# A four-layer graph network: layer 3's diagonal parts turned into y's banks, five rows of partial sums per row block, and the first row block alone

## The edit

The plan of partial sums has other lengths and, from row block 14, five steps instead of seven. The copies of partial sums stand between the two halves of a row block's conversion. The first row block's degrees, `g` and products are made alone instead of with the second. In layer 3 the diagonal parts, now kept unmixed, are transposed into the two banks 4 and 5, which otherwise hold the projected `y`, and VectorE adds them to the four sums.

```diff
-BURST = 7
-LENGTHS = (8, 10, 12, 14, 14, 14, 20, 21, 28, 28)
+BURSTS = (7, 5)
+LENGTHS = (8, 10, 12, 14, 12, 15, 15, 15, 20, 15)
...
-        there = 2 * (j // 2) + 2
+        there = 2 * (j // 2) + 2 if j > 0 else 1
...
-        while len(steps) < BURST and u < len(units) and at < min(units[u][2], there):
+        while len(steps) < BURSTS[j >= T // 2 - 2] and u < len(units) and at < min(units[u][2], there):
...
-                    copied_behind[min(j + 3, T - 1)].append(u)
+                    (copied_behind[j + 3] if j + 3 < T else copied_last).append(u)
+
+        def weighed(j):
+
+            return j + 1 if j < 2 else j // 2 + 2
...
             for i in range(T // 2):
-                pe.wait_ge(g0_made, i + 1)
-                if i + 1 < T // 2:
-                    transpose_h(i + 1)
+                if i > 0:
+                    pe.wait_ge(g0_made, weighed(2 * i + 1))
+                    if i + 1 < T // 2:
+                        transpose_h(i + 1)
                 for b in range(2):
                     j = 2 * i + b
+                    if i == 0:
+                        pe.wait_ge(g0_made, weighed(j))
+                        if b == 1:
+                            transpose_h(1)
...
+                if layer == 3 and s == 0:
+                    pe.wait_ge(diag_taken, 2 * i + 2)
...
-                if ends and layer == 3 and k in DIAG_OF:
-                    pe.wait_ge(diag_part_in[i], 16)
-                    for q in range(CT):
-                        done = nc.tensor.matmul(bank[BANK_OF[k]][:, q * P:(q + 1) * P], diag_part(i, k)[:, q, :], ident[:, :],
-                                                start=False, stop=(q == CT - 1), skip_group_check=(k == 6))
                 if ends:
                     done.then_inc(product_done, 1)
+
+            def turn_diag(i, half):
+
+                pe.wait_ge(diag_part_in[i], 16)
+                if half == 1:
+                    pe.wait_ge(y_read, 3 * NCH + 2 * i)
+                else:
+                    pe.wait_ge(diag_taken, 2 * i + 1)
+                for k in range(KT):
+                    for q in range(CT):
+                        done = nc.tensor.transpose(bank[4 + k][:, q * P:(q + 1) * P],
+                                                   diag_parts[:, i, half, q, k * P:(k + 1) * P], ident[:, :])
+                done.then_inc(diag_turned, 1)
...
+                        if layer == 3:
+                            turn_diag(i, 1)
                     for k in left:
+                        if layer == 3 and k == 5:
+                            turn_diag(i, 0)
...
+                            if layer == 3 and k == 3:
+                                turn_diag(i, 1)
...
             for j in range(T):
-                convert(j)
-                if j == 0:
-                    copy_hT(0)
+                convert(j, 0)
                 for u in copied_behind[j]:
...
-                if j % 2 == 0 and j > 0:
+                    copy_partial(u)
+                convert(j, 1)
+                if j % 2 == 0:
                     copy_hT(j // 2)
+            for u in copied_last:
+                copy_partial(u)
...
+                if g_ >= 2 * NC and (s, k) == (1, 0):
+                    act.wait_ge(diag_taken, 2 * (g_ - 2 * NC) + 2)
...
             for i in range(T // 2):
                 lower_pair(i)
+                if i == 0:
+                    weigh(0, 1)
                 if i + 1 < T // 2:
                     norm_pair(i + 1)
-                weigh_pair(i)
+                weigh(2 * i + 1, 1 if i == 0 else 2)
...
-                    to = to.rearrange("p q (s m) -> p q s m", s=2)
-                    by = diag_scale[:, :, at:at + CT].rearrange("p s (q a) -> p q s a", a=1).to_broadcast([P, CT, 2, P])
+                    by = diag_scale[:, at:at + CT].rearrange("p (q a) -> p q a", a=1).to_broadcast([P, CT, C])
                     last = V.tensor_tensor(to, to, by, ALU.mult)
-                after(last)
-                after(V.tensor_tensor(g_low[:, :, P:C], g_low[:, :, P:C], g_low[:, :, 0:P], ALU.subtract))
-                V.tensor_tensor(g_low[:, :, P:C], g_low[:, :, P:C], g_top[:, :, P:C], ALU.subtract).then_inc(diag_part_made, 1)
+                last.then_inc(diag_part_made, 1)
+
+            def add_diag(i, half):
+                dve.wait_ge(diag_turned, 2 * i + (1 if half else 2))
+                g_ = step_of(3, i)
+                if half:
+                    dve.wait_ge(sum_made, summed(g_, 1))
+                    dve.wait_ge(sum_copied, 3 * g_ + 2)
+                    V.tensor_tensor(sum_11[:, :], sum_11[:, :], bank[4][:, :], ALU.add)
+                    V.tensor_tensor(sum_12[:, :], sum_12[:, :], bank[5][:, :], ALU.subtract).then_inc(diag_taken, 1)
+                else:
+                    dve.wait_ge(sum_made, summed(g_, 4))
+                    V.tensor_tensor(sum_21[:, :], sum_21[:, :], bank[4][:, :], ALU.add)
+                    V.tensor_tensor(sum_22[:, :], sum_22[:, :], bank[5][:, :], ALU.add).then_inc(diag_taken, 1)
...
                     add_sum(g_, sum_11, 7, sum_21, ALU.subtract)
                     if layer == 1:
                         conv(i, 5)
+                    if layer == 3:
+                        add_diag(i, 1)
...
+                    if layer == 3:
+                        dve.wait_ge(diag_taken, 2 * i + 1)
                     add_sum(g_, sum_11, 1, sum_11, ALU.add)
                     add_sum(g_, sum_22, 2, sum_22, ALU.subtract, swap=True)
+                    if layer == 3:
+                        add_diag(i, 0)
```

More of the change, by code:

```diff
@@ L196, in build @@
         diag_both = part(5 * CW, 2 * CW)
[L197 to L202, removed]
+        diag_parts = field[:, 2 * REGION:3 * REGION].bitcast(F32).rearrange("p (i t q c) -> p i t q c", i=NC, t=2, q=CT)
         ident = sb("ident", [P, P], F32)
@@ L208, in build @@
         deg = sb("deg", [P, T], F32)
-        diag_scale = sb("diag_scale", [P, 2, T], F32)
+        diag_scale = sb("diag_scale", [P, T], F32)
         dinv1 = sb("dinv1", [P, T], F32)
@@ L306, in build @@
         slab_patched = sem("slab_patched")
+        diag_turned = sem("diag_turned")
+        diag_taken = sem("diag_taken")
         diag_part_made = sem("diag_part_made")
@@ L340, in partials_up_to @@
             return sum(1 for uch, _, _ in units if uch <= ch)
-        copied_behind = {j: [] for j in range(T)}
+        copied_behind, copied_last = {j: [] for j in range(T)}, []
         for j, steps in enumerate(bursts):
@@ L442, in load_diag_part @@
                 sp.wait_ge(diag_part_stored[i], 16)
-                sp.dma_start(diag_parts[:, i], diag_dram[i]).then_inc(diag_part_in[i], 16)
+                sp.dma_start(diag_parts[:, i].rearrange("p t q c -> p (t q c)"), diag_dram[i]).then_inc(diag_part_in[i], 16)
             spill_raw(0)
@@ L511, in rsqrt_var, with rsqrt_deg @@
                 pool.tensor_tensor(root[:, 2:4], radicand[:, 2:4], power[:, 2:4], ALU.pow).then_inc(pair_root_made, 1)
-            def rsqrt_deg(i):
-                pool.wait_ge(deg_pair_made, i + 1)
-                pool.tensor_tensor(root[:, 0:2], radicand[:, 0:2], power[:, 0:2], ALU.pow).then_inc(deg_root_made, 1)
+            def rsqrt_deg(j):
+                pool.wait_ge(deg_pair_made, weighed(j))
+                used = slice(j, j + 1) if j < 2 else slice(0, 2)
+                pool.tensor_tensor(root[:, used], radicand[:, used], power[:, used], ALU.pow).then_inc(deg_root_made, 1)
             rsqrt_var(0)
             for j in range(T):
-                if j % 2 == 0 and j // 2 + 1 < T // 2:
+                if j > 0 and j % 2 == 0 and j // 2 + 1 < T // 2:
                     rsqrt_var(j // 2 + 1)
@@ L524, in _ @@
                 pool.tensor_tensor(at, at, ident2[:, :], ALU.subtract, saturate=False).then_inc(diag_added, 1)
-                if j % 2:
-                    rsqrt_deg(j // 2)
+                if j < 2 or j % 2:
+                    rsqrt_deg(j)
+                if j == 0:
+                    rsqrt_var(1)
                 if j == T - 1:
@@ L529, in _ @@
                     pool.tensor_tensor(dinv[:, :], deg[:, :], power[:, 0:T], ALU.pow).then_inc(dinv_made, 1)
-                for u in copied_behind[j]:
+                for u in copied_behind[j] + (copied_last if j == T - 1 else []):
                     pool.wait_ge(partial_copied, u + 1)
@@ L692, in _ @@
                     partial_burst(j, bursts[j])
-                    if b == 0 and i + 1 < T // 2:
+                    if b == (i == 0) and i + 1 < T // 2:
                         input_product(i + 1)
@@ L809, in product @@
                                                 start=(begins and at == places[0] and h == 0 and k != 6),
-                                                stop=(ends and at == places[-1] and h == 1 and (layer < 3 or k not in DIAG_OF)),
+                                                stop=(ends and at == places[-1] and h == 1),
                                                 skip_group_check=(k == 6))
```

(63 more changed lines are left out.)

## The computation

```python
deg = jnp.maximum((adj != 0).astype(jnp.float32).sum(-1), 1.0)
h = jnp.maximum(_layernorm(x, axis=-1), 0.0)
x = x + _L0_gnn_ref(h, adj, L0_gnn_weightr, L0_gnn_weightd, L0_gnn_bias)
...
h = jnp.maximum(_layernorm(x, axis=-1), 0.0)
x = x + _L3_gnn_ref(h, adj, deg[..., None], L3_gnn_W, L3_gnn_b)
return x
# layer 0: leaky_relu(norm(adj + I) @ concat(h[:2048] @ wr, h[2048:] @ wd) + bias)
# layer 1: (norm(adj) @ h) @ W.T + b
# layer 2: tanh((norm(adj + I) @ h) @ W.T + b)
def _L3_gnn_ref(x, adjacency, node_degree, W, b):
    n = adjacency.shape[0]
    a_hat = adjacency + jnp.eye(n, dtype=adjacency.dtype)
    dinv = jax.lax.rsqrt(node_degree)
    a_norm = dinv * a_hat * dinv
    pooled = a_norm @ x + x
    return jax.nn.relu(pooled @ W + b)
```

## Baseline

| what | before |
|---|---|
| measured time, median of 3 | 970.82 us (970.69 to 975.72) |
| the profiled execution's own time | 970.57 us |
| its span | 968.7 us |
| granted TensorE clock, mean | 0.994 |
| busy TensorE / VectorE / ScalarE / GpSimd | 926.0 / 489.6 / 317.5 / 139.8 us |
| TensorE busy in 0 to 20, 20 to 40, 40 to 60, 60 to 80 us | 4.72, 16.44, 14.84, 16.23 us |
| TensorE busy in 100 to 180 us | 80.00 us |
| DMA in 100 to 180 us | 370 to 383 GB/s, busy share 0.98 to 0.99 |
| VectorE busy in 230 to 260 us | 25.47 us |
| VectorE busy in 780 to 960 us | 40.97 us |

### Its profile

The page is one execution under the profiler, slowest core; times in us unless marked ns, Lnnn a source line. Parts: engine busy times, 40 slices in busy tenths (PEclk is TensorE's granted clock), DMA queues, the critical chain, the costliest instruction groups (busy, mean ns, idle before and its releaser), DMA issues.

```text
span 968.7 us, 11921 instructions
## 1 busy us (share of the span) xinstructions
PE 926.0 (96%) x4742; PEld 471.3 (49%) x4742; DVE 489.6 (51%) x1033; ACT 317.5 (33%) x429; POOL 139.8 (14%) x178
## 2 busy tenths in 40 slices
PE   2789999999988999999999999999999999999996
PEld 1344555545444454545545454545545555554554
DVE  4443444337898667584846356472736440311314
ACT  6777777733443213131312132141404110100101
POOL 1122222223231101010111022121200000000000
PEclk9999999999999999999999999999999999999999
DMA  9999999956765675634452466555652676455511
GB/s 372 378 386 353 378 389 368 354 191 250 292 245 194 238 269 196 258 133 174 145 231 81 156 259 231 179 198 180 232 194 110 221 274 217 174 203 195 158 60 43
DMA packets 65974, 221.75 MB, mean 229 GB/s; under 512 B 4480, under 2 KB 43136, under 8 KB 44416
## 3 DMA queue, kind: packets, MB, share of 16 engines
q1 hardware_dynamic: 56480, 182.73, 52.2%
q0 software_dynamic: 5632, 34.61, 8.9%
q10 hardware_dynamic: 3808, 3.67, 1.1%
HBM read 163.84 MB, written 57.15 MB: 228 GB/s over the span
## 4 chain that ended last, share of the span: by engine, by line
PE 81%; DMA 8%; DVE 5%; ACT 3%; issue 2%; SPq 1%; POOL 0%; ACTq 0%; DVEq 0%
PE bank L807 58%; PE bank L657 13%; PE bank L757 6%; DMA arena<-in_adj 6%; PE bank L815 1%; ACT field L876 1%; PE bank L650 1%; DMA x_between_layers<-arena 1%; DVE arena L1169 1%; DMA field<-s_slabs 1%; DVE stats L1020 1%; DVE arena L1185 0%; DVE arena L1235 0%; DVE field L1103 0%; DMA arena<-in_x 0%
## 5 line engine op out<-in xcount | busy, mean ns | idle before, releaser
L807 PE MATMUL bank<-field 128*128 128x512 fp8e4 x2688 | 588.7, 380 | 3.1 <-DVE field L1103 2.9
L807 PEld LDWEIGHTS bank<-field 128*128 128x128 f16 x2688 | 263.4, 98 | 313.4 <-DVE field L1103 3.4
L657 PE MATMUL bank<-field 128*128 128x512 fp8e4 x1024 | 232.0, 384 | 4.8 <-ACT arena L897 4.2
L657 PEld LDWEIGHTS bank<-field 128*128 128x128 f16 x1024 | 101.1, 99 | 121.1 <-issue 5.9
L876 ACT ACTIVATE field<-arena,tiny 128x2048 fp8e4<-128x2048 f32 x64 | 128.1, 2001 | 48.1 <-DMA arena<-in_adj 48.1
L1265 DVE TENSOR_TENSOR arena<-bank,arena 128x512 f32<-128x512 f32 x48 | 32.9, 690 | 203.1 <-PE bank L815 76.8
L963 ACT COPY arena<-bank 128x512 f32<-128x512 f32 x36 | 20.5, 586 | 217.3 <-PE bank L807 193.7
L969 ACT ACTIVATE arena<-arena,pooled_unit 128x512 f16<-128x512 f32 x48 | 33.3, 718 | 178.1 <-DVE arena L1265 113.6
L929 ACT ACTIVATE arena<-arena,ln_bias,ln_scale 128x256 f32<-128x256 f32 x96 | 49.8, 589 | 70.2 <-DVE ln_bias L1197 70.2
L1270 DVE SCALAR_TENSOR_TENSOR arena<-arena,pooled_unit 128x512 f16<-128x512 f32 x48 | 34.9, 748 | 66.6 <-ACT arena L969 66.6
L757 PE MATMUL bank<-slots,arena 128*128 128x256 f16 x576 | 67.0, 273 | 1.0 <-DVE arena L1270 1.0
(11 more groups left out here) (104 smaller groups left out, 534.2 us busy)
## 6 DMA issues: line engine op xcount, KB each, us to landing
arena<-in_adj SPq DMA_DIRECT2D x64, 1024.0 KB, 7.2
field<-s_slabs SPq DMA_DIRECT2D x60, 1024.0 KB, 4.9
s_slabs<-field POOLq DMA_DIRECT2D x24, 1024.0 KB, 4.3
x_between_layers<-arena SPq DMA_DIRECT2D x24, 512.0 KB, 3.2
arena<-x_between_layers SPq DMA_DIRECT2D x24, 512.0 KB, 4.7
arena<-in_x SPq DMA_DIRECT2D x8, 512.0 KB, 4.9
s_slabs<-field SPq DMA_DIRECT2D x4, 1024.0 KB, 6.6
raw_blocks<-field SPq DMA_DIRECT2D x4, 1024.0 KB, 10.8
```

The source lines that it names most:

```text
L657: done = nc.tensor.matmul(bank_[:, :], g[:, j, s, c * P:(c + 1) * P], columns(ch, j), start=(first and s == 0), stop=(last and s == 1))
L807: done = nc.tensor.matmul(bank[BANK_OF[k]][:, :], t_at(layer, b)[:, T_PLACE[k], q, h, :], rhs[:, CHUNKS[layer - 1][b] * CT + q, :], start= ...
```

## A guess before measuring

The prediction took TensorE, busy 926 of 968.7 us, to bound two of the three parts (layer 3, streaming). From 970.8 us it took 5.6 for layer 3 and 2.9 for streaming: about 962.5 us, between 958 and 967.

## Timing with the edit

Change in run time: -0.46%.

The changed kernel takes 967.3 us (median of 20 executions, 961.88 to 973.58); the kernel before, in executions beside it, 972.7 us (20, 968.93 to 975.72). The ratio is 0.9954, 95% interval 0.9941 to 0.9968, so it is faster by 4.5 us, 3.1 to 5.7. That is a gain, but about half of the 8.3 us that were forecast, and the median lies 0.3 us above the range given. The range was counted from 970.8 us for the kernel before, which took 1.9 us more in these executions; the shortfall is in the gain. The profiled execution took 965.6 us, with a span of 963.6 us.

The account below looks back on a forecast made before the run.

Parts of the forecast that it names:

- layer 3's diagonal: Layer 3: 64 transposes replace 128 float32 matmul records, 7.4 us less TensorE work, net 5.6 us less.
- one stall of 1.8 us: Layer 3, first column pair: TensorE waits for two additions of about 0.7 us and handovers, some 1.8 us.
- the end of streaming: End of the load phase: 14.2 us of matmuls move behind it, it ends at 209 us; streaming net 2.9 us less.
- new idle time: TensorE during streaming: its work alone would end at 206 us, expected 209, so 3.3 us idle.
- waits of 3.1 and 2.9 us ahead of layer 1: Between streaming and layer 1: both TensorE waits should vanish, as layer 0's VectorE and ScalarE chain starts about 11 us sooner.
- the first row block alone: Start of streaming: fills idle time before row 0, but the next pair still waits for its loads; worth nothing.
- The feared case: Last six units of streaming: copies hold TensorE, streaming ends near 219 us, time about 976 us; slower given 0.05.

## Looking back

### Why the prediction was half right: layer 3 to the point, streaming mis-sized

**The main cause of the gain is layer 3's diagonal, turned by transposes instead of multiplied.** The prediction said that 128 float32 matmul records with 16.9 us would give way to 64 transposes of about half that, 7.4 us less as records overlap, with one stall of 1.8 us, net 5.6 us. The trace shows 64 transposes with 8.3 us, a stall of 1.47 us where TensorE waits for VectorE's two additions in the first column pair, and 5.61 us less from the start of layer 3's products to the last projections. That stretch is the same wherever it was traced: 219.40 to 219.41 us in the six kernels that hold this part, whatever their streaming was, and 225.01 to 225.02 us in the two that do not. The times say it less sharply. With this part alone put into the kernel before, the measured time fell by 3.2 us (1.7 to 4.7); with all the rest of the change but not this part, the kernel took 1.6 us more than before (0 to 3.1), which puts this part at 6.0 us by the other way round. So the gain of 4.5 us is 5.6 us from layer 3, less what streaming costs (0 to 3.1 us by itself). The Trainium skill, in Perfetto Trace Analysis, section Transposes, advises a transpose instead of a standard matmul wherever a transpose is what is wanted; the trace agrees, 8.3 against 16.9 us for the same 64 blocks.

**The step that failed is the end of streaming.** The prediction had the plan's 14.2 us of matmuls leave streaming, streaming end 11 us sooner (at 209 instead of 220 us) and waits of 6 us behind it disappear, net 2.9 us faster (6.0 less its 3.3 us of new idle time is 2.7). With the streaming parts alone the kernel got 1.6 us slower. Call the end of streaming the mark: TensorE's product of the largest weights, right behind the last row block. The mark came 7.64 us sooner, at 212.28, though the last conversion of that execution started 3 us earlier than in the execution before; at the same loads it would come near 215.3 and so 4.6 us sooner, not 11 (an estimate: 202.20 plus the 13.1 us told below).

The prediction let streaming end 5 us behind the end of the last conversion (209 against 204), and named copies of partial sums as what holds TensorE behind the loads. Measured were 11.1 us, with no wait for a copy. It left out what has to come between a row block's conversion and its matmuls: root, scales and `g` of the last pair on VectorE and GpSimd, 3.5 us from the conversion's end at 201.2 to 204.7. Behind that chain stand another 7.55 us of TensorE's work, the last two row blocks with five steps between them. In the kernel before, TensorE lagged far enough for the chain to be hidden: it was busy for all of 100 to 180 us, and VectorE had `g` of the last pair ready at 207.9 us, while TensorE came to row block 30 only near 211.5 (an estimate, half of the 52 matmuls behind 205.91):

```profile
207.02 0.88 DVE L1066 SCALAR_TENSOR_TENSOR field<-bank,y_scale,field 128x256 f16<-128x256 f32 x2
...
205.91 11.39 PE L657 MATMUL bank<-field 128*128 128x512 fp8e4 x52
```

Its mark lay 17.7 us behind the start of the last conversion. A pair of row blocks took TensorE 12.97 us there near the end of streaming and takes 11.24 us with five steps. So it catches up with the loads, idles 4.2 us between 100 and 180 us, and ends at a fixed distance from the last load: 13.10, 13.11 and 13.11 us behind the start of the last conversion in three kernels whose loads ended up to 8 us apart. Taking the five steps behind row block 30 away as well moved that distance down by 1.1 us and lengthened the rest by 2.3 us: what is shifted out comes back.

**What comes behind was sized right, by another mix.** The prediction expected waits of 3.1 and 2.9 us ahead of layer 1 to vanish, since VectorE's chain starts sooner while TensorE has more to do. The first vanished, the second went from 2.9 only to 2.1 us. But the clock gave something too. In the kernel before:

```profile
283.92 1.51 PE L712 MATMUL bank<-ident,arena 128*128 128x128 f32 x8 [3.05 <-DVE arena L1235]
285.22 12.27 PE L657 MATMUL bank<-field 128*128 128x512 fp8e4 x50
```

Behind the 3.05 us wait 50 matmuls took 12.27 us where 50 elsewhere take 10.96, and 8 transposes 1.51 instead of 1.04 us, and the granted clock from 284 to 298 us was 0.88; in the changed kernel it was 1.00 there. Together 3.05 + 0.8 + 1.8 = 5.6 us. So 14.2 - 5.6 = 8.6 us should come behind, 8.2 were measured, for 7.6 us won ahead, and the trace up to layer 3 is 0.55 us longer, not 2.9 us shorter.

**The rest of streaming.** That the first row block alone is worth nothing was right as far as it shows: with the first two row blocks weighed together and the copies as before, the kernel took 967.59 us beside 967.3. The feared case, that copies of partial sums hold TensorE, did not occur: no wait for them is left in the changed kernel's trace. With the plan of before put back into the changed kernel it took 967.66 us: the plan is worth 0 within about 2 us.

**What stays open.** How far each execution's load pace weighs in. The last conversion started anywhere from 197.3 to 207.0 us in eight executions of the same loads, and this moves the whole time as much as the plan does. At the same load pace the traces would make the new plan some 4 us dearer (it ends 4.6 us sooner behind the last load, and 8.2 us more follow); the times say 1.6 us dearer without layer 3's part (0 to 3.1) and no dearer with it. Nor is it shown why layer 3's part alone measured 3.2 us and not the 5.6 of its stretch. Whether the seven steps also held the loads back was not settled.

### What to carry to other kernels

A cheaper instruction on an engine that is busy all through pays its difference, less the waits that come with it (5.6 us here, with a new wait of 1.5); work that is only moved from before to behind a load phase pays nothing unless the engine idles on one side. Before giving a saturated load phase less work, work out when the engine would catch up with the loads: from there the phase ends at the last load plus the whole chain from that load to its last matmul, and that chain, however well hidden today, belongs in the sum.

### What the runs showed of the hardware

A wait of 2 to 3 us on TensorE could cost more than itself. Behind one of 2.46 us, in the changed kernel with six steps per row block and none behind row blocks 29 and 30, 12 matmuls took 4.45 us and the next 12 took 2.75. The mean granted clock was 0.61 over 210.9 to 215.3 us, against 1.00 over 199 to 210: most of the first 12 ran at 1.2 instead of 2.4 GHz. The Trainium skill, in TensorE: Matmul & The Clock Gate, section The HAM clock gate, says that the slow clock is the default and that activity releases it; these rows agree.

The length of the wait alone did not decide it. The changed kernel waited 2.11 us ahead of layer 1, and the granted clock over the 4.4 us behind was 0.61; with the first two row blocks weighed together it waited 2.12 us at the same place, and the clock behind was 1.00. With layer 3's part alone 14 matmuls behind a wait of 3.61 us took 3.19 us, the usual time.

The same 64 loads of 1,024 KB took up to 9.7 us more or less from one execution to the next, with the DMA engines busy 0.95 or more of most stretches. The changed kernel's 20 executions spread over 11.7 us, those of the same kernel with seven steps over 4.2 us (10 executions), those of the kernel before over 6.8 us (20). That fits a kernel which keeps pace with its loads and passes their pace on, but it is not shown: with seven steps and layer 3's part alone the last conversion started 4.5 us later than in the kernel before, and the mark came 4.9 us later too.
